# Relative attention without score stacks in DRAM: float32 projections masked in place, values applied to two heads at a time, one store per head

## The edit

The bf16 parts, `stack_dram`, its stores and its loads are gone. VectorE keeps queries in float32 (`QU`, `QV`), and keys and positions (`KM`, `PM`) in four masked forms, r = 0 to 3, in which only one head of each 32-row group is not zero. A score tile is one float32 matmul over 32 rows. There are two copies of queries, keys and positions, the second with its halves of 64 rows swapped, so that the tiles n and n + 1 of one head lie in different row groups. Heads are taken in the order 0, 4, 8, 12, 1, 5, ... and two consecutive heads share one apply, one PSUM copy, one fold and one division. The position scores of a head go out in one transfer. The lead of position scores over content scores is 5 steps instead of 4.

```diff
 def rows_of(w, copy):                       # new
+    g = (w % NR + 2 * copy) % NR
+    return slice(RQ * g, RQ * g + RQ), (w % H1) // NR
+def pair_at(step):                          # new
+    w = step - LEAD - 2
+    return w // 2 if 0 <= w < WORK and w % 2 else None
-LEAD = 4
+LEAD = 5
# rel_pe
-        e.matmul(c.u_ps[n % 2], c.QV[:, cl % 2, g, n * P:(n + 1) * P], c.PR[:, h // 2, :], start=True, stop=True
+        e.matmul(c.u_ps[n % 2], c.QV[rows, b % 2, copy, n * P:(n + 1) * P], c.PM[rows, copy, r, :],
+                 start=True, stop=True).then_inc(c.u_made, 1)
-        e.matmul(c.c_ps[n % 2], c.QU[:, cl % 2, g, n * P:(n + 1) * P], c.KR[:, cl % 2, g // 2, :],
+        e.matmul(c.c_ps[n % 2], c.QU[rows, b % 2, copy, n * P:(n + 1) * P], c.KM[rows, b % 2, copy, r, :],
-        for jb in range(NT):
-            t = e.matmul(c.o_ps[32 * jb:32 * jb + 32, :], c.V[:, b % 2, jb, h, :], c.EX[:, w % 2, jb, :],
-                         start=True, stop=True)
+        for first in (0, 2):
+            for second in range(2):
+                for odd in range(2):
+                    jb, at = first + odd, 32 * (2 * second + odd)
+                    t = e.matmul(c.o_ps[at:at + DV, :], c.V[:, b % 2, jb, h + NR * second, :],
+                                 c.EX[:, (2 * pair + second) % 4, jb, :], start=first == 0, stop=first == 2)
# rel_dve, once per batch and copy
+        if name in ("q0", "q1"):
+            e.tensor_scalar(as_tiles(c.QU[:, b % 2, copy, :]), in_tiles(c.j_ps), c.cols[:, at:at + 1], None, ALU.add)
+            e.tensor_scalar(as_tiles(c.QV[:, b % 2, copy, :]), in_tiles(c.j_ps), c.cols[:, at + 1:at + 2], None, ALU.add
+        if name in ("k0", "k1"):
+            for r in range(NR):
+                t = e.tensor_scalar(c.KM[:, b % 2, copy, r, :], c.j_ps, c.cols[:, at:at + 1], c.mask[:, r:r + 1],
+                                    ALU.add, ALU.mult)
# rel_sp
-    def load_stacks(cl):
...
# rel_act: the store
-        if n % 2:
-            two = slice(n - 1, n + 1)
+        if n == NT - 1:
...
-            e.dma_start(k.shift_dram[w % NK].rearrange("(p n) c -> p n c", p=P)[:, two, :], c.U[:, i, two, :]
+            e.dma_start(k.shift_dram[w % NK].rearrange("(p n) c -> p (n c)", p=P),
+                        c.U[:, i, :, :].rearrange("p n c -> p (n c)")).then_inc(c.stored[i], 16)
# distance attention: PSUM banks and order
-SHARED_BANKS = {("rows",): "sums", ("values", 0): "values", ("values", 1): "sums"}
+SHARED_BANKS = {("gate", 1): "values", ("values", 0): "values", ("values", 1): "sums"}
-        if u >= 3:
-            e.wait_ge(d.sums_logged, u - 2)
# dist_dve: clamp(u, 1) ahead of rows_rest(u + 1), gate(u - 1, 0) ahead of rows_parts(u + 1)
# dist_act: rows_high(u + 1) ahead of invert(u - 2)
```

More of the change, by code:

```diff
@@ L145, in dist_banks @@
     for use in PRJ:
-        name = SHARED_BANKS.get(use[:1] if use[0] == "rows" else (use[0], use[-1]))
+        name = SHARED_BANKS.get((use[0], use[-1]))
         if name is None:
@@ L244, in project @@
         bank = bank_of(use)
+        if part == 3 and pr == 1 and u:
+            e.wait_ge(d.gated, 2 * u)
         if u == 0 and pr == 0:
@@ L515, in dist_dve @@
             keep_gate(u - 1, 1)
+        if now:
+            clamp(u, 1)
         if after:
             rows_rest(u + 1)
-        if now:
-            clamp(u, 1)
         if u + 2 < UNITS and (u + 2) % NG == 0:
             keep_x((u + 2) // NG)
+        if before:
+            gate(u - 1, 0)
         if after:
             rows_parts(u + 1)
-        if before:
-            gate(u - 1, 0)
         if now:
@@ L596, in dist_act @@
         b = out_batch(u - 1) - 1
+        if after:
+            rows_high(u + 1)
         if 2 <= u < UNITS + 2:
             invert(u - 2)
-        if after:
-            rows_high(u + 1)
         if b >= 0:
@@ L928, in experts_pe, with experts_act @@
             beside(e)
[L931 removed]
+def experts_act(e, k, x):
     for i in range(EX + 2):
@@ L988, with head_of, rows_of, heads_of @@
 H1, DH = 16, 8
-HB = H1 // 2
-STACK = 6 * DH
+DV = DH + 1
+RQ, NR = 32, 4
 SCALE = float(DH) ** -0.5
 WORK = B * H1
-LEAD = 4
+LEAD = 5
 NU, NK = 2, 4
 NE = 8
-SPLITS = ((0, 0, 0, 1, 1, 2), (0, 0, 0, 1, 1, 2), (0, 1, 2, 0, 1, 0))
+def head_of(w):
+    b, at = divmod(w, H1)
+    return b, NR * (at % NR) + at // NR
+def rows_of(w, copy):
+    g = (w % NR + 2 * copy) % NR
[3 more added lines that the diff above has]
+    return w // 2 if 0 <= w < WORK and w % 2 else None
+def heads_of(pair):
+    b, h = head_of(2 * pair)
+    return b, h, slice(h, h + NR + 1, NR)
 def rel_plan():
-    begin = ("sum", "sum_dev", "x2", "dev", "xn", "xnt", "q", "k", "mid", "v", "send")
+    begin = ("sum", "sum_dev", "x2", "dev", "xn", "xnt", "q0", "q1", "k0", "k1", "v")
     finish = ("heads", "out", "y_dev", "x3", "x3t", "f0", "f1", "f2", "f3", "soft", "fexp", "silu", "coef", "mix",
@@ L1018, in rel_plan @@
     first = [(name, 0) for name in begin]
-    uses = [("cols",), ("p",)] + first
+    uses = [("cols",), ("p", 0), ("p", 1)] + first
     for step in range(WORK + LEAD + 3):
         uses += before[step] + half[step, 0] + half[step, 1]
-        if 0 <= step - LEAD - 2 < WORK:
-            uses.append(("fold", step - LEAD - 2))
+        if pair_at(step) is not None:
+            uses.append(("fold", pair_at(step)))
     uses += ending
-    banked = ("cols", "p", "xnt", "q", "k", "v", "heads", "out", "x3t", "f0", "f1", "f2", "f3", "fold")
+    banked = ("cols", "p", "xnt", "q0", "q1", "k0", "k1", "v", "heads", "out", "x3t", "f0", "f1", "f2", "f3", "fold")
     uses = [u for u in uses if u[0] in banked]
@@ L1034, in rel_first_buffers @@
     c = Bag()
[L1035 to L1045, removed]
+    c.Wq, c.Wk = sb("c_Wq", [P, 2, D]), sb("c_Wk", [P, 2, D])
+    c.Wv, c.Wo = sb("c_Wv", [P, D]), sb("c_Wo", [P, D])
+    c.cols = sb("c_cols", [P, 8])
+    c.mask, c.mask16 = sb("c_mask", [P, NR]), sb("c_mask16", [P, H1])
+    c.bv, c.bo = sb("c_bv", [P, D]), sb("c_bo", [P, D])
+    c.QU, c.QV = sb("c_QU", [P, 2, 2, T]), sb("c_QV", [P, 2, 2, T])
+    c.KM, c.PM = sb("c_KM", [P, 2, 2, NR, T]), sb("c_PM", [P, 2, NR, T])
+    c.V, c.fold = sb("c_V", [P, 2, NT, H1, DV]), sb("c_fold", [P, 2 * DV])
+    c.fWT, c.fbb = sb("f_WT", [P, 2 * D + NE]), sb("f_bb", [P, 2 * D])
+    c.loaded, c.f_loaded = sem("c_loaded"), sem("f_loaded")
     c.stored = [sem(f"c_stored{i}") for i in range(NU)]
@@ L1054, in rel_first_buffers @@
     c.t_made, c.pv_made = sem("c_t_made"), sem("c_pv_made")
-    c.hi_made = [sem(f"c_hi_made{n}") for n in range(3)]
-    c.mid_made = [sem(f"c_mid_made{n}") for n in range(3)]
     c.u_kept, c.exps_made = sem("c_u_kept"), sem("c_exps_made")
@@ L1061, in rel_first_buffers @@
     c.o_rstd, c.f_exps, c.f_silu = sem("f_o_rstd"), sem("f_exps"), sem("f_silu")
-    c.rows_made, c.zero_made, c.f_WT_made = sem("c_rows_made"), sem("c_zero_made"), sem("f_WT_made")
+    c.rows_made, c.mask_made, c.f_WT_made = sem("c_rows_made"), sem("c_mask_made"), sem("f_WT_made")
     c.j_read, c.mixed, c.rest_less, c.ot_made = sem("c_j_read"), sem("c_mixed"), sem("c_rest_less"), sem("c_ot_made")
-    c.recip = sem("c_recip")
-    c.low_made = [sem(f"c_low_made{n}") for n in range(3)]
+    c.recip, c.o_blank = sem("c_recip"), sem("c_o_blank")
     c.sum_step, c.sum_moments, c.x2_made = sem("j_step"), sem("j_moments"), sem("c_x2_made")
@@ L1072, in rel_first_buffers, with rel_passing_buffers @@
     return c
+def rel_passing_buffers(c, sb):
+    c.peT, c.fraw = sb("c_peT", [P, T]), sb("f_raw", [P, 2, D])
+    c.rows, c.Wp = sb("c_rows", [1, 6, D]), sb("c_Wp", [P, 2, D])
 def rel_second_buffers(k, c, sb):
@@ L1098, in rel_views @@
     c.o_ps, c.j_ps = k.ps[3][:, 0, :], k.ps[3][:, 1, :]
-    c.n_view = c.j_ps[:, 0:NT * (DH + 1)].rearrange("p (n c) -> p n c", n=NT)
+    c.n_view = c.j_ps[:, 0:NT * 2 * DV].rearrange("p (n c) -> p n c", n=NT)
 def row_of(ap):
     return ap.rearrange("(a e) -> a e", a=1)
[L1106 to L1109, removed]
 def rel_first_sp(e, k, c):
@@ L1118, in rel_first_sp @@
     e.dma_start(c.fbb[:, D:2 * D], row_of(ins["L1_ffn_b1"]).broadcast_to([P, D])).then_inc(c.f_loaded, 16)
-    for tile, name in ((c.Wq, "Wq"), (c.Wk, "Wk"), (c.Wp, "Wp"), (c.Wv, "Wv"), (c.Wo, "Wo")):
+    for tile, name in ((c.Wv, "Wv"), (c.Wo, "Wo")):
         e.dma_start(tile[:, :], ins["L1_attn_" + name]).then_inc(c.loaded, 16)
+    for tile, name in ((c.Wq, "Wq"), (c.Wk, "Wk"), (c.Wp, "Wp")):
+        w = ins["L1_attn_" + name]
+        e.dma_start(tile[:, 0, :], w).then_inc(c.loaded, 16)
+        for to, at in ((0, D // 2), (D // 2, 0)):
+            e.dma_start(tile[:, 1, to:to + D // 2], w[:, at:at + D // 2]).then_inc(c.loaded, 16)
     for n, name in ((0, "bq"), (1, "bk"), (4, "ln_g"), (5, "ln_b")):
@@ L1142, in rel_first_pool @@
         e.wait_ge(c.blank, q + 1)
[L1143 to L1154, removed]
+        own = c.fold[:, DV * (q // 2):DV * (q // 2) + DV]
```

(173 more changed lines are left out.)

69 lines of the change are left out of this document (10 added, 59 removed).

## The program it belongs to

```python
q = (xn @ Wq + bq).reshape(B, S, H, dh)         # dh = 8, H = 16, S = 512
k = (xn @ Wk + bk).reshape(B, S, H, dh)
v = (xn @ Wv + bv).reshape(B, S, H, dh)
p = (pe @ Wp).reshape(S, H, dh)
content = jnp.einsum('bihd,bjhd->bhij', q + u_bias, k)
pos = jnp.einsum('bihd,jhd->bhij', q + v_bias, p)
pos = _relative_shift(pos)                      # zero column in front, reshape, drop the first row
attn = jax.nn.softmax((content + pos) * scale, axis=-1)
head = jnp.einsum('bhij,bjhd->bihd', attn, v).reshape(B, S, Dm)
```

## The kernel as it stood

| quantity | before |
|---|---|
| time, median of 3 runs | 2570.69 us (2564.87 to 2573.41) |
| profiled execution, own time / span | 2584.37 us / 2582.6 us |
| PE, DVE, ACT, POOL busy | 76%, 63%, 56%, 45% |
| DMA issues `stack_dram<-c_PART` | 150 of 128 KB |
| DMA issues `c_QV`, `c_QU`, `c_KR` `<-stack_dram` | 32 of each, 192 KB, 12.3 to 14.0 us to landing |
| DMA issues `shift_dram<-c_U` | 256 of 513 KB, 8.0 us to landing |
| DMA issues `c_SK<-shift_dram` | 128 of 1024 KB, 9.1 us to landing |
| L1681 DVE copy of the applied values | 128 of 688 ns |
| L426 DVE waits for ACT L561 in the first stage | 143.0 us |

### One profiled run, no edit

The page is one execution under the profiler, slowest core; times in us unless marked ns, Lnnn a source line. Parts: engine busy times, 40 slices in busy tenths (PEclk is TensorE's granted clock), DMA queues, the critical chain, the costliest instruction groups (busy, mean ns, idle before and its releaser), DMA issues. The chain is left out here.

```text
span 2582.6 us, 31882 instructions
## 1 busy us (share of the span) xinstructions
PE 1965.5 (76%) x10891; PEld 989.4 (38%) x10891; DVE 1632.4 (63%) x3614; ACT 1440.6 (56%) x1707; POOL 1167.9 (45%) x705
## 2 busy tenths in 40 slices
PE   6889898989899898951076257878887877878885
PEld 2234232323233242320055124544545454535453
DVE  4556655556656665628932245868686877777775
ACT  4766666767766666620043145656565656556662
POOL 1777777777777777752088211212121212111220
PEclk9899898989999898975588668989898898989997
DMA  4201001010101010112087399998999898989991
GB/s 96 76 18 31 19 19 30 18 30 14 27 19 31 18 27 18 26 34 49 0 174 140 68 290 326 300 328 274 321 289 319 286 317 298 302 276 313 283 307 45
DMA packets 217227, 377.93 MB, mean 146 GB/s; under 512 B 55622, under 2 KB 153708, under 8 KB 200684
## 3 DMA queue, kind: packets, MB, share of 16 engines
q1 hardware_dynamic: 171756, 235.11, 32.6%
q10 hardware_dynamic: 36864, 134.50, 14.5%
q0 software_dynamic: 8448, 6.30, 1.8%
HBM read 187.60 MB, written 169.87 MB: 138 GB/s over the span
## 5 line engine op out<-in xcount | busy, mean ns | idle before, releaser
L640 POOL TENSOR_TENSOR a_S<-a_S 128x1024 f32<-128x1024 f32 x256 | 476.9, 1894 | 322.1 <-ACT a_S L575 322.1
L1317 POOL TENSOR_SCALAR x<-x,c_MX 128x512 f32<-128x512 f32 x128 | 200.1, 1563 | 882.0 <-DVE c_MX L1667 882.0
L420 DVE TENSOR_SCALAR a_S<-ps 128x1024 f32<-128x1024 f32 x256 | 301.6, 1220 | 213.1 <-PE ps L295 213.1
L1667 DVE CUSTOM_DVE_ANT_0 x<-ps,c_SK 128x512 f32<-128x512 f32 x512 | 333.2, 686 | 141.8 <-DMA c_SK<-shift_dram 69.4
L1507 ACT ACTIVATE c_EX<-ps,eps_cols 128x1024 f32<-128x1024 f32 x256 | 284.6, 1112 | 239.7 <-PE ps L1409 189.1
L1494 ACT ACTIVATE c_U<-ps 128x512 f32<-128x512 f32 x512 | 279.4, 595 | 182.3 <-PE ps L1390 135.8
L1409 PE MATMUL ps<-ident,x 128*128 128x128 f32 x2048 | 293.9, 291 | 80.7 <-issue 39.3
L570 ACT ACTIVATE a_S<-a_S,eps_cols 128x2048 f32<-128x2048 f32 x128 | 249.3, 1995 | 128.0 <-DVE a_S L420 128.0
L1409 PEld LDWEIGHTS ps<-ident,x 128*128 128x128 f32 x2048 | 255.8, 151 | 149.0 <-issue 94.5
L645 POOL TENSOR_TENSOR a_W<-a_S 128x1024 f32<-128x1024 f32 x128 | 312.5, 2472 | 0.0
L295 PE MATMUL ps<-a_QP,a_KP 64*128 64x512 f32 x1024 | 288.6, 687 | 0.0
(11 more groups left out here) (236 smaller groups left out, 2608.4 us busy)
## 6 DMA issues: line engine op xcount, KB each, us to landing
shift_dram<-c_U ACTq DMA_DIRECT2D x256, 513.0 KB, 8.0
c_SK<-shift_dram SPq DMA_DIRECT2D x128, 1024.0 KB, 9.1
stack_dram<-c_PART SPq DMA_DIRECT2D x150, 128.0 KB
a_RR<-a_RC SPq DMA_DIRECT2D x256, 64.0 KB, 2.0
e_W<-in_L_ffn_W SPq DMA_DIRECT2D x48, 256.0 KB, 3.5
j_A<-acc_dram SPq DMA_DIRECT2D x32, 256.0 KB, 12.5
acc_dram<-zeros SPq DMA_DIRECT2D x24, 256.0 KB, 3.5
c_QV<-stack_dram SPq DMA_DIRECT2D x32, 192.0 KB, 12.3
```

The lines of the kernel that those rows point to most:

```text
L420: e.tensor_scalar(d.S[:, s, 2 * pr + odd, 2 * half:2 * half + 2, :], score_ps[odd][:, :, :], TINY, None, ALU.max).then_inc(d.clamped, 1)
L640: e.tensor_tensor(w, w, w, ALU.mult).then_inc(d.squared, 1)
L1667: e.tensor_tensor_reduce(c.TS[:, s, n, :], c.c_ps[n % 2], c.SK[:, w % NK, n, :], 1.0, -3.0e38, ALU.add, ALU.max, c.MX[:, s, n:n + 1]).then ...
```

## Measured

The edit saved 6.6% of the run time.

| quantity | before | after |
|---|---|---|
| time, median of 3 runs | 2570.69 us | 2400.2 us (2393.23 to 2406.52) |
| ratio, 95% interval | | 0.934 (0.9291 to 0.9388) |
| profiled execution, span | 2582.6 us | 2398.4 us |
| last normalisation of the first stage ends | 1154.2 us | 1045.0 us |
| first and last head of the relative attention, by POOL's subtraction | 1510.2, 2535.3 us | 1411.0, 2345.1 us |

The change saves 170 us. The spans differ by 184 us, because the profiled execution before was 14 us above its median. Of these, 109 us are there when the first stage ends, in which only banks, waits and the order of instructions were changed. From that end to the first head it takes 10 us more than before (366 instead of 356 us), the heads take 91 us less (934 instead of 1025 us), and what follows the last head takes 6 us more.

The account below looks back on a forecast made before the run. It took PE and DVE as nearly full in the relative attention, about 6.4 us per head, with stack round trips on the path. 2571 - 200 + 40 - 15 - 15 = 2381, rounded up to 2385 us, range 2310 to 2480.

Parts of the forecast that it names:

- the round trips: Relative attention: bf16 parts stored and loaded back once per batch, 220 to 240 us on the path, 200 us counted as saved.
- a shorter start: A shorter start was to save 15 us.
- the store: Relative attention: position scores leave later, in a transfer twice as long, lifting a head's step to perhaps 6.7 us, costing 40 us.
- the distance attention: First stage: its changed order was to save 15 us.
- The float32 tiles: Relative attention scores: float32 matmuls in place of bf16 cost PE some 0.3 us more per head.
- four row groups run at once: Relative attention scores: four float32 tiles in a row overlap, about 0.25 us each; without overlap, near 3100 us.
- half the folds: Relative attention: PE gets about 0.4 us per head back from half the folds.

## Looking back

### Why the prediction was right about the time and wrong about its parts

The forecast was 2385 us, with 2310 to 2480 us as its range; the change took the kernel from 2570.69 to 2400.2 us. The time lies in the range, but by luck: the relative attention was forecast to give 175 us (200 for the round trips and 15 for a shorter start, less 40 for the store) and gave 57 us, and the distance attention was put at 15 us and gave 116 us. The two errors, 118 us too much and 101 us too little, nearly cancelled.

**The main cause of the gain is the distance attention, put at 15 us.** With its changed banks, waits and order alone the kernel went from 2564.28 to 2448.29 us, 116 us; with the relative attention changed alone to 2507.18 us, 57 us; together 170 us. Within it the cause is the PSUM bank: the matmul of the squared rows no longer waits for a bank that ScalarE reads only after four sigmoids. With the banks and ScalarE's order alone, VectorE's left as before, the kernel took 2431.37 us, 133 us less. The banks were not tried without ScalarE's order, so what that order gives by itself is not measured; the idle time that is gone is the one that ended on the shared bank. The idle time of TensorE before this matmul fell from 115.4 to 2.3 us; some came back in a wait for GpSimd, 10.2 to 41.6 us. TensorE's own busy time for the same work fell from 987 to 949 us, since it had no gaps of 5 us after which it ran at the lower clock. The profile before already showed VectorE waiting 143.0 us for ScalarE's first part of the rows, which was a result of the same jam (9.0 us after). The prediction looked at who waits longest, not at what the busiest engine (TensorE, 86% of the stage) stands still for, and so gave the stage a guess.

**The round trip of the stacks was priced at 200 us and is worth 84 us.** The prediction added a store of 11.66 us and a load of 19.44 us, as the chain of waits shows them, for each batch (8 x 31.1 is 249 us, where it wrote 220 to 240), and took off only some tens of microseconds for work that goes on meanwhile. Storing and loading the stacks for the first batch only, all batches then computing with these, took 84 us away (2479.99 us), 12 us for each of seven batches. The step that failed is to read a stretch of the chain as time lost. In the stretch from 1836 to 1871 us of the kernel before, TensorE was still busy for 24.48 of 35 us (the number ahead of the first bracket):

```profile
1836.00:1871.00 35.00, 24.48 (x143) 16.34 (x143) 18.39 (x59) 14.76 (x20) 4.69 (x3) 0.82 1.05 328
```

The heads whose position scores were already out went on; the wait made four of a batch's 16 steps longer, two of them by 5 and 7 us. The page before had a nearer number, the idle time of TensorE that ended on this load, 71.0 us in the whole kernel:

```profile
L1390 PE MATMUL ps<-c_PR,c_QV 128*128 128x512 bf16 x512 | 209.5, 411 | 86.4 <-DMA c_KR<-stack_dram 71.0
```

A false check was at hand: a batch takes about 132 us, its clean steps 6.3 us, and with 31 us for the stacks the sum 16 x 6.3 + 31 closes. But the preparation of the next batch is left out of it; it makes the last two steps of a batch 11 to 13 and 9 to 11 us long, before as after, and with the stacks gone they stay 11.9 and 9.3 us.

**The float32 tiles.** That four row groups run at once was right: four tiles take 1.07 us, where one over the full array takes 0.99 us. The price was said to be 0.3 us per head and to be paid back by half the folds, 0.4 us per head. The folds did give that: their busy time fell from 131.6 to 64.8 us, 0.5 us per head. With one bf16 matmul over all rows for each tile in the changed kernel, which gives up the precision and the choice of head, the time fell to 2333.61 us, 65 us or 0.5 us per head less, somewhat more than the 0.2 us per group of four tiles, twice a head, that the timeline shows. So 84 us came from the round trips, 65 us went to the tiles, and to get to the measured 57 us the rest (shared apply, copy, fold and division, the split into bf16 parts that is gone, the first batch's round trip, the masked copies, the lead) must have given some 38 us. That is a remainder, not a measurement, and it supposes that the parts add.

**The store.** The prediction charged 40 us because one store of a whole head starts later and is longer, and expected the step to rise from 6.4 to 6.7 us. The clean steps are 6.65 us (5.1 and 8.2 by turns), but not for that reason: with two stores per head as before, the changed kernel took 2398.36 us, the same, while one bf16 matmul for each tile brought these steps to some 5.9 us. The store's 40 us were not there; the step is set by TensorE.

**The shorter start.** It was put at 15 us less. From the end of the first stage to the first head the time grew instead, from 356 to 366 us (365 us with the relative attention changed alone). Only the first batch was shorter by more than the others, 107.7 instead of 131.9 us; what made it so was not tested.

**VectorE's order.** It was not judged by itself. It costs 17 us (2448.29 against 2431.37 us with the old order); TensorE then waits 41.5 instead of 27.4 us for GpSimd's sums and 22.6 instead of 13.8 us for VectorE's clamps. The trace shows at least one reason: VectorE's last part of the rows takes 2217 instead of 1142 ns, 34.5 us more in the stage. It was fast, 0.75 us, where no elementwise work of GpSimd ran beside it, and up to 2.45 us with the old order and 5.13 us with the new where some did. How much of the 17 us that makes was not tested.

### What to carry to other kernels

Begin with the engine that is busiest in a stage and ask what each of its idle stretches ended on; where the profile says only "issue", lay its timeline beside those of the other engines at that moment. Two uses that share a PSUM bank tie the writer of the one to the reader of the other: here a short matmul stood behind 7.7 us of unrelated sigmoids, and TensorE stood idle for up to 5.1 us in 22 of 32 units. And the length of a transfer in the chain of waits is not its price: compare the lengths of the steps with and without it, because prefetched work runs on underneath. A total that comes out right does not confirm its terms: here each has to be measured by itself.

### What the runs showed of the hardware

After an idle stretch of 5.14 us TensorE did the same eight instructions in 1.93 us that took 1.06 us in a unit without the gap. The busy time and the granted clock (the number before the last two) of the kernel before say why:

```profile
455.00:464.00 9.00, 9.00 (x50) 2.98 (x48) 4.83 (x7) 8.97 (x7) 0.56 (x1) 1.00 0.01 2
464.00:471.00 7.00, 2.00 (x6) 0.68 (x4) 3.67 (x4) 6.97 (x5) 7.00 (x5) 0.89 0.00 0
471.00:474.50 3.50, 3.36 (x14) 0.85 (x16) 0.67 (x1) 1.36 (x3) 3.50 (x2) 0.50 0.22 53
```

The clock was full (2.4 GHz) before the gap and half (1.2 GHz) behind it. A gap thus costs more than its length: without these gaps, the busy time over the stage is 38 us less. The Trainium skill, "TensorE: Matmul & The Clock Gate", section "What's actually happening", says that an idle array falls to 1.2 GHz and a busy one runs at 2.4 GHz; the trace agrees.

Four float32 tiles of 32 rows on four row groups took 1.07 us against 4 x 0.99 us one after the other, 3.7 times as fast. The Trainium skill, the same page, section "Measured speedup vs the span model", gives 3.07 times for four tiles of 32 rows and 512 columns; this kernel's float32 tiles, two instructions each, did better, and the measurement decides here.

Two of VectorE's instructions became slower in the first stage without a change of their own. Its product for the division (128x512 float32, both operands in SBUF) took 0.68 to 0.69 us in every case in which no elementwise instruction of GpSimd ran beside it, and between 0.68 and 2.8 us beside one. Before, 60 of 64 ran free, after only 25, and the mean rose from 762 to 1646 ns, 57 us more of VectorE's time. The other is the last part of the rows, told above. The runs show this in these two kernels; what decides how much slower one gets was not looked into.
